# A Householder loop with its matrix turned over: Q kept by products, the norm by a power on GpSimd

### Which function is being tuned?

```python
degv = A.sum(axis=0) + A.sum(axis=1) - jnp.diagonal(A)
dinv = degv ** (-0.5)
Ln = dinv[:, None] * (jnp.diag(degv) - A) * dinv[None, :]
_, U = jnp.linalg.eigh(Ln)
agg = jnp.einsum('vn,bvd->bnd', U, features)
h = relu(agg @ W1 + b1); out = h @ W2 + b2
# ... non-local block on out gives z, of which U z + z is the layer's output
# ... a second layer with two causal 120 x 120 graph kernels follows
```

### What was edited?

The matrix is held with rows and columns in reverse, so that the live part is always rows and columns 0 to live(j) - 1 with live(j) = 119 - j. The pivot is then the last live column.

On TensorE the products now take only the live columns, and the matrix and Q products only the live rows, though never fewer than 66 columns of weights (FULL_TILE). y is made twice, in two banks: VectorE reads the one, ScalarE the other for ys. Q is now turned by TensorE: Q times the identity (old_q) plus an outer product of vn_row and r_row (turn_q) in a PSUM bank, copied back to qt by ScalarE. vn_row and u_row are now tiles of 120 partitions, zero but for the first. The warm products are 4 in a step up to step 61 and 7 from step 62. The update of step j - 1 stands at the head of step j.

The norm is now s2 to the power 0.5 by GpSimd, and ScalarE gives the sign of the pivot. VectorE no longer makes the sign, s2 times the sign, the reciprocal of the norm, the signed norm, the turn, the column v and off; it makes alpha, minus and way. ScalarE makes xcol and the column v. GpSimd keeps the power and the entry v0 of the row; alpha, xcol, the column vcn and the subtraction from Q leave it.

Outside the loop: the Laplacian is symmetrised by two products with the reversed identity in place of a transpose and an addition, and ScalarE copies the vectors in reverse order (z_turned) ahead of their transpose. No square root is left on ScalarE, and the order shows one table load in place of three.

```diff
 WARM_COLUMNS = 256
-WARM_FIRST, WARM_FIRST_STEPS = 5, 24
+WARM_STEP = [(1, 0, 2, 1), (2, 0, 3, 2)]
+NARROW_FROM = 62
+FULL_TILE = 66
 WARM_SOLVES, WARM_SIGNS, WARM_TAIL, WARM_END, WARM_LAST = 76, 12, 18, 6, 3
...
-                pool.wait_ge(hh["x"], n)
-                G.tensor_tensor(c["alpha"][:, :], rowx[j % 2][:, j + 1:j + 2], nudges[:, N:N + 1], ALU.add)
-                pool.wait_ge(hh["xsum"], n)
-                G.tensor_tensor(c["xcol"][:, :], c["xsum"][:, :], nudges[:, j + 1:j + 2], ALU.add).then_inc(hh["xcol"], 1)
+                pool.wait_ge(hh["sq"], n)
+                G.tensor_tensor(c["norm"][:, :], c["s2"][:, :], keep.half_power[0:N, 1:2], ALU.pow).then_inc(hh["norm"], 1)
                 pool.wait_ge(hh["nbeta"], n)
-                pool.wait_ge(hh["xcol"], n)
-                G.tensor_tensor(rowx[j % 2][:, j + 1:j + 2], c["alpha"][:, :], c["nbeta"][:, :], ALU.add).then_inc(hh["v0"], 1)
-                if j:
-                    turn_q(j - 1)
-                pool.wait_ge(hh["vcol"], n)
-                pool.wait_ge(hh["rcp"], n)
-                G.tensor_tensor(c["vcn"][:, :], vcols[j % 2][:, :], pair_inv[:, 1:2], ALU.mult).then_inc(hh["vcn"], 1)
-            turn_q(STEPS - 1)
+                G.tensor_tensor(rowx[j % 2][:, live(j) - 1:live(j)], c["alpha"][:, :], pivot_pair[:, 0, j:j + 1], ALU.add)\
+                    .then_inc(hh["v0"], 1)
...
+            def turn_matrix(j):
+                rows, left = tile_rows(live(j) - 1), live(j) - 1
+                pe.wait_ge(hh["vn"], j + 1)
+                pe.wait_ge(hh["u"], j + 1)
+                nc.tensor.matmul(ps_m[0:rows, 0:left], vn_row[:, 0:rows], u_row[:, 0:left], start=False, stop=False)
+                nc.tensor.matmul(ps_m[0:rows, 0:left], u_row[:, 0:rows], vn_row[:, 0:left], start=False, stop=True)\
+                    .then_inc(hh["upd"], 1)
+            def old_q(j):
+                rows = tile_rows(live(j))
+                nc.tensor.matmul(ps_q[0:rows, 0:N], ident[0:N, 0:rows], qt[:, :], start=True, stop=False)
+            def turn_q(j):
+                rows = tile_rows(live(j))
+                pe.wait_ge(hh["r_row"], j + 1)
+                nc.tensor.matmul(ps_q[0:rows, 0:N], vn_row[:, 0:rows], r_row[:, :], start=False, stop=True)\
+                    .then_inc(hh["q_new"], 1)
             for j in range(STEPS):
                 n = j + 1
+                before_u, before_q, before_y, after_r = WARM_STEP[j >= NARROW_FROM]
+                if j:
+                    old_q(j - 1)
+                    warm(before_u)
+                    turn_matrix(j - 1)
+                    warm(before_q)
+                    turn_q(j - 1)
+                    warm(before_y)
+                pe.wait_ge(hh["xcol"], n)
                 if j:
                     pe.wait_ge(hh["mat"], j)
-                pe.wait_ge(hh["xcol"], n)
-                nc.tensor.matmul(ps_y[0:N, 0:N], c["xcol"][:, 0:1].to_broadcast([N, N]), mat[:, 0:N],
-                                 start=True, stop=True).then_inc(hh["y"], 1)
+                xcol, rest = c["xcol"][:, 0:1].to_broadcast([N, N]), slice(0, live(j))
+                nc.tensor.matmul(ps_y[0:N, rest], xcol, mat[:, rest], start=True, stop=True).then_inc(hh["y"], 1)
+                nc.tensor.matmul(ps_y2[0:N, rest], xcol, mat[:, rest], start=True, stop=True).then_inc(hh["y_again"], 1)
                 pe.wait_ge(hh["vcol"], n)
-                nc.tensor.matmul(ps_p[0:N, 0:N], vcols[j % 2][:, 0:1].to_broadcast([N, N]), mat[:, 0:N],
-                                 start=True, stop=True).then_inc(hh["p"], 1)
+                vcol = vcols[j % 2][:, 0:1].to_broadcast([N, FULL_TILE])
+                nc.tensor.matmul(ps_p[0:FULL_TILE, rest], vcol, mat[:, rest], start=True, stop=True).then_inc(hh["p"], 1)
+                rows, left = tile_rows(live(j) - 1), live(j) - 1
+                nc.tensor.matmul(ps_m[0:rows, 0:left], ident[0:N, 0:rows], mat[:, 0:left], start=True, stop=False)
                 if j:
                     pe.wait_ge(hh["qt"], j)
-                nc.tensor.matmul(ps_r[0:N, 0:N], vcols[j % 2][:, 0:1].to_broadcast([N, N]), qt[:, :],
-                                 start=True, stop=True).then_inc(hh["r"], 1)
-                nc.tensor.matmul(ps_m[0:N, 0:N], ident[0:N, 0:N], mat[:, 0:N], start=True, stop=False)
-                warm(WARM_FIRST if j < WARM_FIRST_STEPS else 2)
-                pe.wait_ge(hh["u"], n)
-                pe.wait_ge(hh["vn"], n)
-                nc.tensor.matmul(ps_m[0:N, 0:N], vn_row[:, :], u_row[:, 0:N], start=False, stop=False)
-                nc.tensor.matmul(ps_m[0:N, 0:N], u_row[:, :], vn_row[:, 0:N], start=False, stop=True).then_inc(hh["upd"], 1)
-                warm(3)
+                nc.tensor.matmul(ps_r[0:FULL_TILE, 0:N], vcol, qt[:, :], start=True, stop=True).then_inc(hh["r"], 1)
+                warm(after_r)
+            old_q(STEPS - 1)
+            turn_matrix(STEPS - 1)
+            turn_q(STEPS - 1)
...
-            def root(j):
-                act.wait_ge(hh["sq"], j + 1)
-                A(c["norm"][:, :], c["s2"][:, :], ACT.Sqrt, bias=keep.half_power[0:N, 4:5]).then_inc(hh["norm"], 1)
-            root(0)
+            def sign_of_first(j):
+                act.wait_ge(hh["x"], j + 1)
+                A(c["sign"][:, :], rowx[j % 2][:, live(j) - 1:live(j)], ACT.Sign, bias=keep.half_power[0:N, 4:5]).then_inc(hh["sign"], 1)
+            def row_for_q(j):
+                act.wait_ge(hh["r"], j + 1)
+                A(r_row[0:1, :], ps_r[0:1, 0:N], ACT.Copy, scale=-1.0).then_inc(hh["r_row"], 1)
+            def take_matrix(j):
+                left = live(j) - 1
+                act.wait_ge(hh["upd"], j + 1)
+                A(mat[0:left, 0:left], ps_m[0:left, 0:left], ACT.Copy).then_inc(hh["mat"], 1)
...
+            def take_q(j):
+                act.wait_ge(hh["q_new"], j + 1)
+                A(qt[0:live(j), :], ps_q[0:live(j), 0:N], ACT.Copy).then_inc(hh["qt"], 1)
...
+                rest = slice(0, live(j))
+                sign_of_first(j)
+                if j:
+                    row_for_q(j - 1)
+                act.wait_ge(hh["xsum"], n)
+                A(c["xcol"][:, :], c["xsum"][:, :], ACT.Identity, bias=nudges[:, live(j) - 1:live(j)]).then_inc(hh["xcol"], 1)
+                if j:
+                    take_matrix(j - 1)
+                act.wait_ge(hh["nbeta"], n)
+                act.wait_ge(hh["xcol"], n)
+                A(vcols[j % 2][:, :], ident[0:N, live(j) - 1:live(j)], ACT.Identity, bias=c["xcol"][:, 0:1],
+                  scale=pivot_pair[:, 0, j:j + 1]).then_inc(hh["vcol"], 1)
+                if j:
+                    take_q(j - 1)
+                act.wait_ge(hh["rcp"], n)
+                act.wait_ge(hh["y_again"], n)
+                A(ys[:, rest], ps_y2[0:N, rest], ACT.Copy, scale=pair_inv[:, 0:1]).then_inc(hh["ys"], 1)
+                act.wait_ge(hh["v0"], n)
+                A(vn_row[0:1, rest], rowx[j % 2][0:1, rest], ACT.Copy, scale=pair_inv[0:1, 1:2]).then_inc(hh["vn"], 1)
...
-                V.tensor_scalar(c["sign"][:, :], first, 0.0, -0.5, ALU.is_ge, ALU.add).then_inc(hh["sign"], 1)
                 dve.wait_ge(hh["sq"], n)
-                V.scalar_tensor_tensor(c["mask"][:, :], first, first, c["s2"][:, :], ALU.mult, ALU.is_ge)
+                V.scalar_tensor_tensor(c["mask"][:, :], first, first, c["s2"][:, :], ALU.mult, ALU.is_ge).then_inc(hh["mask"], 1)
+                V.tensor_scalar(c["alpha"][:, :], first, NUDGE, None, ALU.add)
                 dve.wait_ge(hh["sign"], n)
-                V.tensor_tensor(c["s2sign"][:, :], c["s2"][:, :], c["sign"][:, :], ALU.mult).then_inc(hh["s2sign"], 1)
+                V.tensor_scalar(c["minus"][:, :], c["sign"][:, :], -2.0, None, ALU.mult).then_inc(hh["minus"], 1)
+                dve.wait_ge(hh["mask"], n)
+                V.scalar_tensor_tensor(c["s2m"][:, :], c["mask"][:, :], HUGE, c["s2"][:, :], ALU.mult, ALU.add)
+                dve.wait_ge(hh["minus"], n)
+                V.scalar_tensor_tensor(c["way"][:, :], c["mask"][:, :], c["minus"][:, 0:1], c["sign"][:, :],
+                                       ALU.mult, ALU.add).then_inc(hh["way"], 1)
                 dve.wait_ge(hh["norm"], n)
-                V.reciprocal(c["inv"][:, :], c["norm"][:, :])
-                V.tensor_tensor(c["nsign"][:, :], c["norm"][:, :], c["sign"][:, :], ALU.mult).then_inc(hh["nsign"], 1)
-                dve.wait_ge(hh["s2sign"], n)
-                V.tensor_scalar(c["turn"][:, :], c["mask"][:, :], -2.0, 1.0, ALU.mult, ALU.add)
-                V.scalar_tensor_tensor(c["s2m"][:, :], c["mask"][:, :], HUGE, c["s2"][:, :], ALU.mult, ALU.add)
-                dve.wait_ge(hh["nsign"], n)
-                V.scalar_tensor_tensor(c["nbeta"][:, :], c["s2sign"][:, :], c["inv"][:, 0:1], c["nsign"][:, :],
-                                       ALU.mult, ALU.add).then_inc(hh["nbeta"], 1)
+                dve.wait_ge(hh["way"], n)
```

(18 more changed lines are left out.)

70 lines of the change are left out of this document (35 added, 35 removed).

### What does the profiler show before the change?

The page is one execution under the profiler, slowest core; times in us unless marked ns, Lnnn a source line. Parts: engine busy times, 40 slices in busy tenths (PEclk is TensorE's granted clock), DMA queues, the critical chain, the costliest instruction groups (busy, mean ns, idle before and its releaser), DMA issues. The chain is left out here.

```text
span 830.2 us, 15686 instructions; the slowest of 8 cores (813.9 to 830.2 us)
## 1 busy us (share of the span) xinstructions
PE 752.4 (91%) x4041; PEld 533.7 (64%) x4041; DVE 650.2 (78%) x4407; ACT 337.8 (41%) x1070; POOL 200.8 (24%) x709
## 2 busy tenths in 40 slices
...
DMA packets 11220, 18.07 MB, mean 22 GB/s; under 512 B 2441, under 2 KB 3075, under 8 KB 11131
## 3 DMA queue, kind: packets, MB, share of 16 engines
...
...
## 5 line engine op out<-in xcount | busy, mean ns | idle before, releaser
L64 PE MATMUL hh_warm<-idle 128*128 128x256 bf16 x763 | 129.8, 284 | 0.0
L64 PEld LDWEIGHTS hh_warm<-idle 128*128 128x128 bf16 x763 | 68.3, 102 | 20.0
L373 ACT ACTIVATE y_scaled<-hh_y,off_and_ab_inv 120x119 f32<-120x119 f32 (+58 forms) x118 | 36.8, 311 | 72.4 <-DVE junk_y L509 72.4
L1435 POOL TENSOR_TENSOR rs<-ve,half_power 120x1 f32<-120x1 f32 x16 | 8.8, 548 | 232.3 <-DVE ve L1792 232.3
L659 DVE SCALAR_TENSOR_TENSOR pivot_table<-q_inv,fold_noff,pivot_table 120x12 f32<-120x12 f32 (+1 forms) x354 | 64.5, 224 | 0.0
L365 ACT ACTIVATE hh_c_norm<-hh_c_s,half_power 120x1 f32<-120x1 f32 x118 | 34.8, 295 | 61.7 <-DVE junk L475 61.7
L656 DVE RECIPROCAL q_inv<-pivot_table 120x12 f32<-120x12 f32 (+1 forms) x354 | 59.6, 209 | 0.1
L276 PE MATMUL hh_matrix<-u_row,vn_row 1*120 1x120 f32 x236 | 54.6, 310 | 4.6 <-DVE u_row L529 2.3
L196 POOL TENSOR_TENSOR qt<-qt,q_add 120x120 f32<-120x120 f32 x118 | 52.6, 446 | 12.9 <-ACT q_add L383 6.0
L260 PE MATMUL hh_y<-mat_a,hh_c_xcol 120*120 120x120 f32 x236 | 55.1, 315 | 0.2 <-POOL hh_c_xcol L204 0.2
L276 PEld LDWEIGHTS hh_matrix<-u_row,vn_row 1*120 1x120 f32 x236 | 33.0, 176 | 33.5 <-DVE u_row L529 33.5
...
## 6 DMA issues: line engine op xcount, KB each, us to landing
...
```

What stands on the lines that cost most here:

```text
L64: nc.tensor.matmul(bank[:, 0:WARM_COLUMNS], idle[:, 0:P], idle[:, 0:WARM_COLUMNS], start=True, stop=True)
L373: A(ys[:, rest], ps_y[0:N, rest], ACT.Copy, scale=pair_inv[:, 0:1]).then_inc(hh["ys"], 1)
```

### How fast was the old version?

| what | before |
|---|---|
| median of 3 runs | 831.54 us (831.43 to 831.95) |
| the profiled execution, whole time | 832.28 us |
| its span, slowest core (core 0) | 830.2 us |
| spans of all cores | 813.9 to 830.2 us |
| busy PE / PEld / DVE / ACT / POOL | 752.4 / 533.7 / 650.2 / 337.8 / 200.8 us |
| first L475 of the loop, last L529 of the loop | 8.91 and 330.18 us |
| instructions on core 0 | 15686 |

### What did the forecast say?

Matrix and vector loops were both taken to bound each step. Step gains of 17.7 us, plus 0.8 for fewer hold-ups, less 0.4 at the start, made 18.1: 813.5 us forecast, range 800 to 829.

### What happened to the run time?

New time over old: 0.983, so faster.

The changed kernel takes 818.05 us (median of 4 runs, 815.8 to 818.9) against 831.63 before: ratio 0.983, 95% interval 0.981 to 0.986. The profiled execution took 818.9, 13.4 less than the one before. Forecast were 18.1 less and 813.5. All cores run the loop alike; behind it some pairs of cores have a stretch of lowered clock, which pairs differs from run to run, and the slowest core is one that has it.

A forecast was written before the change was run, and what follows sets the result against it.

The forecast's parts named there:

- Both loops bind; the step becomes the longer: Each loop step: matrix and vector loops both set its 2.70 us at 70 columns; afterwards the longer sets it.
- Power 0.55 to 0.60, VectorE not held up: GpSimd's power of the squared norm takes 0.55 to 0.60 us, bounds 0.55 and 0.81, without delaying VectorE.
- lock rival: GpSimd and VectorE lock each other in the loop: some 8 us slower at 0.81 a power, or 57; chance together 0.06.
- nbeta at 151.06: Vector loop at 70 columns: nbeta starts 0.04 us later than its 151.02 before the change.
- end about then: VectorE's mask, alpha, minus, s2m and way beside the power, about 0.65 us, end about when nbeta starts.
- nbeta to v y 0.52, v y to row 0.64: Vector loop behind nbeta: 0.52 us to v y against 0.81 before, then an unchanged 0.64 to the row.
- from v y on nothing changes: Vector loop: the part from v y to the next row keeps its 0.64 us.
- the prediction's own signs of being wrong: VectorE waiting for p ahead of nh, a power of 0.7 or more, or a loop clock below 1.
- Matrix loop 2.93 / 2.49 / 2.38: TensorE's chain of outer products, copy, y, v y, row, u: its step in us at 116, 70 and 32 columns.
- Clock: Granted clock stays 1.00 in the loop; rival: it falls in late steps, twenty such steps give 853, chance 0.07.
- The stretch of 0.81: Lowered clock behind the loop; a rival had the moved start free slow cores of it, 798.5 us, chance 0.07.
- a forecast 0.4: Start, ahead of the loop: two products of 4 passes in place of one transpose cost 0.4 us more.

The follow-up runs named there:

- e1: Changed kernel with TensorE's two double waits named in the other order; 804.21 us, ratio to before 0.984, loop 305.6 against 306.8.
- e6: Changed kernel with v's column made by VectorE right behind nbeta, as before the change, not by ScalarE; 830.16 us, ratio to before 0.997.
- e5: Changed kernel with alpha made by GpSimd ahead of its power, no longer by VectorE; 819.87 us, ratio to before 0.985.
- e3: Changed kernel with one more small GpSimd operation ahead of each power, which starts 0.27 us later; 822.53 us, ratio to before 1.006.
- e9: Changed kernel with VectorE's small operations ahead of nbeta reordered to mask, minus, alpha, way, s2m; 813.46 us, ratio to before 0.978.
- e2: Changed kernel with VectorE's double waits swapped: way before norm, p before vyh; 806.69 us, ratio to before 0.986.
- e11: Changed kernel with e9's order, e1's swaps, way named before norm, p and r in two parts and fewer warm products from step 30; 811.58 us, ratio 0.975.

### Why was the prediction right or wrong?

- **Both loops bind; the step becomes the longer** held. In wide steps the matrix loop sets it (e1 shortens them), at 70 and 34 columns the vector loop (e1 leaves them, e6 lengthens them).
- **Power 0.55 to 0.60, VectorE not held up**: right. It took 0.55 us in all 118 steps, and way took 0.22 beside it. The lock rival fell. The Trainium skill (SBUF — State Buffer, "SBUF: two separate sides") would have way begin behind the power; it began 0.19 before the power's end (146.78 against 146.97). That the two engines do meet is seen in e5's addition, 0.45 beside VectorE's wide operations where the same kind takes 0.19 alone.
- **"nbeta at 151.06", 0.89 after the norm's start, plus 0.05**: mis-sized, 0.99. The forecast let the operations beside the power "end about then"; they were the later ones (e3: power 0.11 ahead; e9: -0.06 by their order). Way ends only 0.03 after the power, and the other 0.08 come from its being named last: with way named first nbeta is at 0.95 (e2), all but the forecast 0.94.
- **nbeta to v y 0.52, v y to row 0.64**: 0.55 and 0.67. ab to reciprocal is 0.28, not 0.25, and "from v y on nothing changes" left out that nh now waits for p. That was one of the prediction's own signs of being wrong, and it came, by 0.04: p ends at 1.96, just ahead of vyh at 1.99, but is named last, and nh starts 0.11 after p. With the term above these are the 0.11 us of the step at 70 columns; 0.11 there and 0.08 at 34 make about the 3.1 us missing in the middle of the loop.
- **Matrix loop 2.93 / 2.49 / 2.38**: the outer products shorten as forecast (copy 0.17 earlier than at full width), but the reactions were taken as 0.04 to 0.07 and measured 0.14 where the swapped names decide. In the step of 32 columns y does stand behind the warm products, but that loop isn't the one that sets the step: at 34 columns y ends 0.12 ahead of v y's start, and v y follows the reciprocal's start by 0.08, as it does wherever the reciprocal comes last.
- **Clock**: 1.00 in the loop, and in e11 with fewer warm products too. The stretch of 0.81 stayed. The start cost nothing against a forecast 0.4, and no cost shows of what rides behind the loop.
- **The total**: 13.4 us less of the 18.1 forecast. Steps of 116, 70 and 32 columns gained -0.01, 0.09 and 0.10 (against core 0 before) where 0.02, 0.20 and 0.17 were forecast, so the total lies in the range by the range's width and not because the steps came out.
